# Splitting q and k of the first batch by quads of heads, in an attention and mixture-of-experts kernel

## Chip, cores and metric

The kernel runs on one core of one Trainium2 chip. The metric is the device time of one execution in microseconds (us). The kernel before was run three times: 785.95, 786.52 and 787.71 us, median 786.52.

## What is computed

The input is x of 4 batches, 1024 tokens and 128 columns, in float32. First comes an attention layer with 16 heads of 8 columns, then a mixture-of-experts layer with 8 experts (the two best are taken) and a shared one, each with a layer norm behind it.

```python
xn = _rms_norm(x, ln1_w)
q, k, v = [(xn @ W).reshape(B, S, HEADS, HEAD_DIM) for W in (Wq, Wk, Wv)]
q = _normalize_kq(q)            # q * rsqrt(sum(q * q) + 1e-6), per head
k = _normalize_kq(k)
attn = (einsum('bqhd,bkhd->bhqk', q, k) + bias) * scale
attn = softmax(where(causal, attn, -1000000.0))
y = einsum('bhqk,bkhd->bqhd', attn, v).reshape(B, S, E) @ Wo + x
y = relu(_rms_norm(y, ln2_w) @ W1) @ W2 + y
x = _layernorm(x + y)
x = _layernorm(x + moe(x))
```

(`moe`, and the list over q, k and v, stand here for longer lines of the reference.)

## The kernel before

**Rounds.** The program is written out by hand for five engines, each with its own queue, and they meet at semaphores alone. Rounds run from -1 to 4. In round v the scores of batch v are made (stage "b"), q, k and v of batch v+1 are prepared (`a_stage`), and batch v-1 goes through the layers behind the attention (`c_stage`). A round has 48 blocks. A block is a quad of 4 heads, a chunk of 512 queries and a tile of 128 keys; a quad has 12 blocks, so that quads 0 to 3 begin at blocks 0, 12, 24 and 36. The first four blocks of a quad are of its first chunk of queries, and their widths are 512, 384, 256 and 128 queries, as what lies behind the diagonal is left out; the other eight are of the second chunk. The table STAGES says behind which block each step of `a_stage` and `c_stage` stands.

**A block.** PE makes the four score matmuls of the block (L572), into five PSUM banks in turn, so that scores wait for the exponentials of five units before. VectorE (DVE) adds the bias near the diagonal (`near`, L1215 for one head, L1220 for two heads that share a bank); blocks 4, 5 and 6 of a quad have none. ScalarE (ACT) makes the exponentials (L856). PE multiplies them with v one block later (`pv`, L589). Behind the last block of a chunk DVE copies the sums out (`o_evacuate`, L1225), PE turns them (L601), and DVE divides by the row sums two blocks later (`o_normalise`, L1235 to L1241).

**q and k.** For each half of the tokens (4 of 8 tiles) DVE sums the squares that POOL made (`qk_ss`, L1094), takes three Newton steps to the reciprocal root (`qk_rs`, L1106 to L1117), multiplies q and k by it (`qk_n`, L1124) and splits the result into three bf16 parts of a 64-wide slot for each tile and head (`split`). A split has five steps: a cast (L1143), a subtraction (L1145), a cast (L1143), two subtractions (L1147 and L1148) and four copies of 32-bit words (L1153 to L1155). All but the last are followed by a wait for their own result (`linked`). The slots lie in `mem`; `sp` then turns them with DMA transposes (`stack`, L450), two for each quad and half of the tokens, k into `kt_mem` and q into `qt_mem`, and PE's first scores of a quad wait for all four of its transposes (semaphore `stacked`). Before, a split covers all 16 heads of a half, and `sp` waits for the split of a half only at quad 0:

```python
if g == 0:
    sp.wait_ge(qk_split, 2 * bb + half + 1)
```

In round -1, which prepares the first batch, no scores run beside. Its splits are placed by STAGES between the Newton steps of the second half and behind `qk_n` of the second half. Then follows round 0: scores of the first batch, and preparation of the second. In it DVE's queue holds, in the order in which it is written: `near` of the block, `o_evacuate` and `o_normalise` where due, then the steps of `a_stage`. POOL's squares of q and k in round 0 are L959, one in block 12 and one in block 16.

Of the kernel before, what the change touches and what calls it, by code (L numbers as in the profile page):

```python
# [14 lines left out]
P = 128  # L15
# [65 lines left out]
def later(b):  # L81

    return not (isinstance(b, int) and b == 0)
# [118 lines left out]
SPLIT_STEPS = 5  # L202
LINKS_A, LINKS_C = 35, 31
CONSTS = 6


def bass_postln_attention_moe(nc, x, ln1_w, wq, wk, wv, rel_bias, rel_bias_t, scale, wo, ln2_w, w1, w2, wr_t,
# [3 lines left out]
    with ExitStack() as ctx:  # L211
# [141 lines left out]
        qk_n_ready = sem("qk_n_ready")  # L353
        qk_split = sem("qk_split")
        stacked = [sem(f"stacked{g}") for g in range(QUADS)]
        v_copied = sem("v_copied")
# [447 lines left out]
        def _(act):  # L804
            def a_stage(bb, name, n):
# [6 lines left out]
                if name == "x_t":  # L812
                    if later(bb):
                        act.wait_ge(qk_split, 2 * bb)
# [243 lines left out]
        def _(dve):  # L1058
# [17 lines left out]
            def linked(ins, sem, bb):  # L1076

                links[sem] += 1
                ins.then_inc(sem, 1)
                dve.wait_ge(sem, (LINKS_A if sem is link_a else LINKS_C) * bb + links[sem])  # L1080

            def by_row(stat, n=TILES):
                return stat.unsqueeze(2).to_broadcast([P, n, E])

            def a_stage(bb, name, n):
                if name == "x_var":
                    links[link_a] = 0
                    dve.wait_ge(x_squared, bb + 1)
# [29 lines left out]
                elif name == "qk_n":  # L1118

                    dve.wait_ge(a_free, a_at(bb, "qkv", TILES - 1) + 1)  # L1120
                    if n or later(bb):
                        dve.wait_ge(qk_split, 2 * bb + n)
                    shape = [P, 2 * PAIRS, 2 * HALF, HD]
                    nc.vector.tensor_tensor(  # L1124
                        qk_n[:].rearrange("p s (g m) d -> p (s g) m d", g=PAIRS),
                        qkv[:, 0:2 * PAIRS, HALF * n:HALF * (n + 1), :].rearrange("p g t (h d) -> p g (t h) d", d=HD),
                        qk_rs[:].rearrange("p s g t h -> p (s g) (t h)").unsqueeze(3).to_broadcast(shape),
                        ALU.mult).then_inc(qk_n_ready, 1)
                elif name == "split":

                    half, step = n // SPLIT_STEPS, n % SPLIT_STEPS
                    rows_h = slice(HALF * HEADS * half, HALF * HEADS * (half + 1))
                    slots = qk_mem.bitcast(BF16).rearrange("p a (n g d) -> p a n g d", n=TILES * HEADS, d=HD)[:, :, rows_h]
                    words = qk_mem.bitcast(I32).rearrange(
                        "p a (n g d) -> p a n g d", n=TILES * HEADS, d=HD // 2)[:, :, rows_h]
                    rest = qk_n[:]
                    if step in (0, 2):
                        if step == 0:
                            dve.wait_ge(qk_n_ready, 2 * bb + half + 1)
                        if n == 0 and later(bb):  # L1140
                            for g in range(QUADS):
                                dve.wait_ge(stacked[g], STACKED * bb)
                        linked(nc.vector.tensor_copy(slots[:, :, :, step // 2, :], rest), link_a, bb)  # L1143
                    elif step == 1:
                        linked(nc.vector.tensor_tensor(rest, rest, slots[:, :, :, 0, :], ALU.subtract), link_a, bb)  # L1145
                    elif step == 3:
                        nc.vector.tensor_tensor(slots[:, 1, :, 6, :], rest[:, 1], slots[:, 1, :, 1, :], ALU.subtract)  # L1147
                        linked(nc.vector.tensor_tensor(slots[:, 0, :, 4, :], rest[:, 0], slots[:, 0, :, 1, :],  # L1148
                                                       ALU.subtract), link_a, bb)
                    else:  # L1150
                        n_th = HALF * HEADS
                        for low in (2, 4):
                            nc.vector.tensor_copy(words[:, 1, :, low:low + 2, :], words[:, 1, :, 0:2, :])  # L1153
                        nc.vector.tensor_copy(words[:, 0, :, 2:6:3, :], words[:, 0, :, 1:5:3, :])
                        nc.vector.tensor_copy(words[:, 0, :, 3:7:3, :],  # L1155
                                              words[:, 0, :, 0:1, :].to_broadcast([P, n_th, 2, HD // 2])).then_inc(qk_split, 1)
                    assert n < 2 * SPLIT_STEPS - 1 or links[link_a] == LINKS_A, links[link_a]
                elif name == "v_mean" and n == 1:
# [87 lines left out]
            def c_stage(bb, name, n):  # L1246
# [12 lines left out]
                elif name == "y_var":  # L1259
                    links[link_c] = 0  # L1260
                    dve.wait_ge(y_squared, bb + 1)
# [65 lines left out]
                elif name == "place":  # L1327
# [5 lines left out]
                    link(nc.vector.tensor_copy(at[:, 0, :], at[:, TILES, :]))  # L1333
                    assert links[link_c] == LINKS_C, links[link_c]
                elif name == "b2":
# [13 lines left out]
            def round_(v, a, b, c):  # L1349
                for i in range(NBLK):  # L1350
# [213 lines left out]
```

## Time and profile before

| what | value |
|---|---|
| three runs | 785.95, 786.52, 787.71 us |
| the profiled execution | 788.13 us, of which the span of its instructions is 786.2 us |
| PE matmul busy | 650.0 us (83%) |
| DVE busy | 505.1 us (64%), 1291 instructions |
| ACT busy | 482.3 us (61%) |
| POOL busy | 262.6 us (33%) |
| chain that ended last, by engine | PE 51%, DVE 24%, ACT 13%, issue 5%, DMA 3%, POOL 3% |

The profile was taken from one execution, whose own time is 1.6 us above the median of the three runs. Times in it are counted from the start of the span. A busy share is a mean over stages that have different limits, so for one edit the place of the edit has to be read: there the chain of waits tells which engine's work ended each wait, and the timeline of one engine shows its instructions in order with the idle time ahead of each.

### The profile page before, as it was taken

How to read it: one execution, taken by the hardware profiler on the slowest of the kernel's cores; microseconds unless marked ns; L12 is line 12 of the kernel's file. 1: busy time of each engine (PE TensorE's matmuls, PEld its weight loads, DVE VectorE, ACT ScalarE, POOL GpSimd, SP SyncE). 2: the span in 40 equal slices, each digit the busy share in tenths (PEclk: the TensorE clock that was granted, in tenths of full speed). 3: DMA queues.
4: the chain of work that ended last, by engine and by line, in shares of the span. 5: the costliest groups of instructions: out<-in, count | busy, mean ns of one | idle time of the engine just before them, and what ended most of it. 6: DMA issues, size and time to landing. Idle time of an engine off the chain costs nothing.

```text
span 786.2 us, 14475 instructions
## 1 busy us (share of the span) xinstructions
PE 650.0 (83%) x4811; PEld 351.5 (45%) x4811; DVE 505.1 (64%) x1291; ACT 482.3 (61%) x1108; POOL 262.6 (33%) x220
## 2 busy tenths in 40 slices
PE   4408978889999999998999999989998999999600
PEld 2202211233332433333333333647667999999600
DVE  3874788657898858898846577313353656665365
ACT  2108868888777778777778778442324555555315
POOL 3310110104204274204353030734431444444463
PEclk9758989999998999999989999999899999999955
DMA  7859001560020940010940000710011222222163
GB/s 192 102 101 160 1 1 28 82 107 1 1 29 1 141 103 1 1 28 1 175 68 2 1 1 1 214 57 0 28 46 50 68 67 64 67 64 68 52 209 107
DMA packets 108246, 48.94 MB, mean 62 GB/s; under 512 B 74183, under 2 KB 103410, under 8 KB 108178
## 3 DMA queue, kind: packets, MB, share of 16 engines
q1 hardware_dynamic: 103590, 39.09, 24.9%
q0 software_dynamic: 4352, 8.99, 3.4%
q8 instruction: 30, 0.49, 0.3%
q10 hardware_dynamic: 252, 0.19, 0.1%
q14 instruction: 22, 0.18, 0.1%
HBM read 20.00 MB, written 12.53 MB: 41 GB/s over the span
## 4 chain that ended last, share of the span: by engine, by line
PE 51%; DVE 24%; ACT 13%; issue 5%; DMA 3%; POOL 3%; SPq 1%; DVEq 0%; ACTq 0%; POOLq 0%
ACT probs L856 11%; PE ps L589 10%; PE ps L770 8%; PE ps L778 8%; PE ps L572 5%; PE ps L712 4%; PE ps L705 3%; PE ps L660 3%; DVE ps L1215 3%; PE ps L621 3%; PE ps L654 2%; DVE ps L1220 2%; POOL rows L1003 2%; DVE qk_n L1145 1%; DVE mem L1143 1%
## 5 line engine op out<-in xcount | busy, mean ns | idle before, releaser
L856 ACT ACTIVATE probs<-ps 128x512 f32<-128x512 f32 (+2 forms) x640 | 309.1, 573 | 117.0 <-DVE ps L1215 70.9
L589 PE MATMUL ps<-probs,v_one 128*9 128x512 f32 (+3 forms) x1536 | 168.1, 511 | 20.5 <-ACT probs L856 16.4
L572 PE MATMUL ps<-qt_mem,kt_mem 64*128 64x512 bf16 (+3 forms) x768 | 126.9, 341 | 39.1 <-DMA qt_mem<-mem 29.4
L1215 DVE TENSOR_TENSOR ps<-ps,mem 128x240 f32<-128x240 f32 (+1 forms) x320 | 100.1, 381 | 26.9 <-PE ps L572 26.2
L572 PEld LDWEIGHTS ps<-qt_mem,kt_mem 64*128 64x128 bf16 x768 | 32.6, 94 | 157.2 <-ACT probs L856 95.9
L1035 POOL DMA_INDIRECT picked<-kt_mem,qt_mem x72 | 69.6, 967 | 94.7 <-DVE kt_mem L1449 90.6
L1003 POOL DMA_INDIRECT rows<-stage,idx x64 | 62.8, 982 | 67.8 <-DVE idx L1332 49.5
L1220 DVE TENSOR_TENSOR ps<-ps,mem 128x256 f32<-128x256 f32 (+1 forms) x128 | 63.8, 543 | 33.2 <-PE ps L572 32.7
L589 PEld LDWEIGHTS ps<-probs,v_one 128*9 128x9 f32 x1536 | 23.7, 89 | 76.5 <-ACT probs L856 51.3
L1449 DVE TENSOR_SCALAR kt_mem<-ps,qt_mem 128x128 f32<-128x128 f32 x72 | 25.2, 350 | 49.3 <-PE ps L778 49.3
L890 ACT ACTIVATE mem<-ps,kt_mem 128x128 f32<-128x128 f32 x144 | 41.1, 371 | 25.6 <-PE ps L770 25.6
L842 ACT ACTIVATE probs<-ps,s_b 128x512 f32<-128x512 f32 x32 | 22.0, 688 | 46.2 <-PE ps L705 46.2
L923 POOL TENSOR_TENSOR v_one<-qkv,ones_f 128x256 f32<-128x256 f32 x16 | 11.2, 707 | 89.1 <-PE ps L589 88.2
L770 PE MATMUL ps<-mem,kt_mem 128*128 128x128 f32 x288 | 38.0, 275 | 0.0
L778 PE MATMUL ps<-kt_mem,mem 128*128 128x128 f32 x288 | 37.9, 275 | 0.0
L959 POOL TENSOR_TENSOR a_work<-qkv 128x1024 f32<-128x1024 f32 x8 | 18.3, 2284 | 57.9 <-ACT qkv L819 57.9
L982 POOL TENSOR_TENSOR y<-c_work 128x1024 f32<-128x1024 f32 x4 | 7.6, 1894 | 85.7 <-DVE c_work L1279 85.7
L660 PEld LDWEIGHTS ps<-w,h_t 128*128 128x128 f32 x256 | 30.1, 191 | 13.3 <-issue 8.4
L654 PE MATMUL ps<-c_t,w 128*128 128x512 f32 x64 | 33.8, 625 | 2.1 <-DVE y L1271 1.2
L712 PE MATMUL ps<-s_w,probs 128*128 128x128 f32 x256 | 32.1, 286 | 3.8 <-ACT probs L842 2.7
L770 PEld LDWEIGHTS ps<-mem,kt_mem 128*128 128x128 f32 x288 | 35.0, 192 | 0.0
L778 PEld LDWEIGHTS ps<-kt_mem,mem 128*128 128x128 f32 x288 | 35.0, 192 | 0.0
(193 smaller groups left out, 1053.1 us busy)
## 6 DMA issues: line engine op xcount, KB each, us to landing
qt_mem<-rows SPq DMA_DIRECT2D x72, 65.0 KB, 1.8
mem<-in_moe_w SPq DMA_DIRECT2D x2, 2048.0 KB, 15.8
xs<-in_x SPq DMA_DIRECT2D x4, 512.0 KB, 6.7
qt_mem<-picked SPq DMA_DIRECT2D x4, 512.0 KB, 5.8
kt_mem<-picked SPq DMA_DIRECT2D x4, 512.0 KB, 6.0
out<-xs SPq DMA_DIRECT2D x4, 512.0 KB, 3.2
mem<-bias_line SPq DMA_DIRECT2D x8, 240.0 KB, 9.1
picked<-kt_mem,qt_mem POOLq DMA_INDIRECT x72, 2.2
```

Source lines behind the costliest of these rows:

```text
L572: nc.tensor.matmul(ps[:, BANK_SCORES + unit % SCORE_SLOTS, cols], k_t[part, g, j // CT, at_k:at_k + P], q_t[part, g, qc, at_q + lo:at_q + ...
L589: mm = nc.tensor.matmul(ps[32 * h:32 * h + HD + 1, BANK_O, lo:CHUNK], v_one[:, 2 * g + h // 2, j, h % 2, :], probs[:, unit % PROB_SLOTS, a ...
L654: nc.tensor.matmul(bank, w_1[:, P * c:P * (c + 1)], c_t[:, CHUNK * half:CHUNK * (half + 1)], start=True, stop=True).then_inc(c_full, 1)
L660: last = nc.tensor.matmul(tile_cols(bank, t), h_t[:, c, P * t:P * (t + 1)], w_2[:, c, :], start=(c == 0), stop=(c == FC - 1))
L712: last = nc.tensor.matmul(tile_cols(ps[:, BANK_O, :], t), sh_h[:, c, P * t:P * (t + 1)], s_w2[:, c, :], start=(c == 0), stop=(c == FC - 1))
L770: last = nc.tensor.matmul(ps[:, k % HBUF, SLOTS * c:SLOTS * (c + 1)], x_w[k % WBUF][:, P * c:P * (c + 1)], x_xt[:, k % XTBUF, :], start=Tr ...
L778: last = nc.tensor.matmul(ps[:, 4 + k % 2, 0:E], x_h[:, k % HBUF, c, :], x_w[k % WBUF][:, HIDDEN + E * c:HIDDEN + E * (c + 1)], start=(c = ...
L856: nc.scalar.activation(probs[:, slot, cols], ps[:, bank, cols], ACT.Exp).then_inc(exp_done, 1)
L1003: nc.gpsimd.indirect_dma_start(out=rows, out_offset=bass.IndirectOffsetOnAxis(ap=idx[:, k, t:t + 1], axis=0), in_=stage[:, k, t, 0:ROW], i ...
L1035: nc.gpsimd.indirect_dma_start(out=picked, out_offset=bass.IndirectOffsetOnAxis(ap=x_rows[:, k, E:E + 1].bitcast(U32), axis=0), in_=x_y[:, ...
L1215: nc.vector.tensor_tensor(bank, bank, bias_near[:, first, off:off + hi - lo], ALU.add).then_inc(near_added, 1)
L1220: nc.vector.tensor_tensor(both, both, bias_near[:, first:first + 3:2, off:off + hi - lo], ALU.add).then_inc(near_added, 1)
```

## The change

For the first batch alone, the split is done by quads of heads: a quad of a half of the tokens has 16 of the 64 rows of heads and tiles that a half has. `qk_n` of the first batch no longer goes to the buffer `qk_n`, but for its two halves to `c_work` and `h_t`, which nothing else needs until round 1, so that it stays there. Quad 0 is split ahead of round 0 (10 steps: five for each half of the tokens). Quads 1, 2 and 3 are split inside round 0, two to six steps behind the `near`, `o_evacuate` and `o_normalise` of a block and ahead of its `a_stage` steps: in block 3 steps 0 and 1 of quad 1; in block 4 steps 2 to 5; in block 5 steps 6 to 9, and steps 0 and 1 of quad 2; in blocks 6 to 9 two steps of quad 2 each; in block 10 steps 0 and 1 of quad 3; in block 11 steps 2 to 5; in blocks 12 and 13 two each. `sp` waits ahead of each pair of transposes of the first batch for the split of that quad and half (`quad_split`). Batches 1 to 3 are split as before. Two waits on `qk_split` that guarded the buffer `qk_n` go for the first batch, and the counts of `link_a` and `link_c` run through.

```diff
+QUAD_STEPS = 2 * SPLIT_STEPS
+LATE_SPLITS = {i: [] for i in range(len(BLOCKS))}
+for quad, blocks in ((1, (3, 4, 4, 5, 5)), (2, (5, 6, 7, 8, 9)), (3, (10, 11, 11, 12, 13))):
+    for step in range(QUAD_STEPS):
+        LATE_SPLITS[blocks[step * len(blocks) // QUAD_STEPS]].append((quad, step))
...
+        first_n = [c_work[:].rearrange("p t e -> p (t e)"), h_t[:, 0:2, :].rearrange("p c s -> p (c s)")]
+        first_n = [m.rearrange("p (s n d) -> p s n d", s=2, d=HD) for m in first_n]
...
             def stack(bb, g, half):
-                if g == 0:
-                    sp.wait_ge(qk_split, 2 * bb + half + 1)
+                if bb == 0:
+                    sp.wait_ge(quad_split, 2 * g + half + 1)
+                elif g == 0:
+                    sp.wait_ge(qk_split, 2 * (bb - 1) + half + 1)
...
+            def split_step(step, rows_h, rest, done):
+                slots = qk_mem.bitcast(BF16).rearrange("p a (n g d) -> p a n g d", n=TILES * HEADS, d=HD)[:, :, rows_h]
...
+                if step in (0, 2):
+                    linked(nc.vector.tensor_copy(slots[:, :, :, step // 2, :], rest), link_a, 0)
...
+            def first_split(g, step):
+                half, step = step // SPLIT_STEPS, step % SPLIT_STEPS
+                if g == 0 and step == 0:
+                    dve.wait_ge(qk_n_ready, half + 1)
+                n = GROUP * HALF
+                rows_h = slice(HALF * HEADS * half + n * g, HALF * HEADS * half + n * (g + 1))
+                split_step(step, rows_h, first_n[half][:, :, n * g:n * (g + 1), :], quad_split)
...
-                        qk_n[:].rearrange("p s (g m) d -> p (s g) m d", g=PAIRS),
+                        (qk_n[:] if later(bb) else first_n[n]).rearrange("p s (g m) d -> p (s g) m d", g=PAIRS),
...
-                elif name == "split":
+                elif name == "split" and later(bb):
...
                             o_normalise(v, n)
+                    for quad, step in LATE_SPLITS[i] if b and v == 0 else ():
+                        first_split(quad, step)
                     for name, n in ORDER[i]:
...
             round_(-1, True, False, False)
+            for step in range(QUAD_STEPS):
+                first_split(0, step)
```

How the instructions stand now is best seen at two places, both on DVE.

On DVE at the end of round -1, before: `qk_n` of the second half of the first batch, its split over all 16 heads (64 rows of heads and tiles), the mean of v, and the first `near` of round 0.

```order
L1124 TENSOR_TENSOR qk_n<-qkv,qk_rs 128x1024
L1143 CAST mem<-qk_n 128x2x64x8
L1145 TENSOR_TENSOR qk_n<-qk_n,mem 128x1024
L1143 CAST mem<-qk_n 128x2x64x8
L1147 TENSOR_TENSOR mem<-qk_n,mem 128x64x8
L1148 TENSOR_TENSOR mem<-qk_n,mem 128x64x8
L1153 COPY mem<-mem 128x64x8 x2
L1154 COPY mem<-mem 128x64x2x4
L1155 COPY mem<-mem 128x64x2x4
L1162 TENSOR_SCALAR v_next<-ps 1x128
L1215 TENSOR_TENSOR ps<-ps,mem 128x240 x8
```

The same place in the changed program (line numbers are those of the changed kernel; L1162 there is `qk_n`, L1179 the mean of v, L1100 to L1112 the split, `c_work` the first half of the tokens and `h_t` the second):

```order
L1162 TENSOR_TENSOR h_t<-qkv,qk_rs 128x1024
L1179 TENSOR_SCALAR v_next<-ps 1x128
L1100 CAST mem<-c_work 128x2x16x8
L1102 TENSOR_TENSOR c_work<-c_work,mem 128x2x128
L1100 CAST mem<-c_work 128x2x16x8
L1104 TENSOR_TENSOR mem<-c_work,mem 128x16x8
L1105 TENSOR_TENSOR mem<-c_work,mem 128x16x8
L1110 COPY mem<-mem 128x16x8 x2
L1111 COPY mem<-mem 128x16x2x4
L1112 COPY mem<-mem 128x16x2x4
L1100 CAST mem<-h_t 128x2x16x8
```

The splits of both halves now stand behind both `qk_n`, at a quarter of the width, and the mean of v stands ahead of them.

On DVE in blocks 11 to 14 of round 0, in the changed program (L1237 and L1232 are `near`, L1242 is `o_evacuate`, L1132 is `qk_ss` of the second batch):

```order
L1237 TENSOR_TENSOR ps<-ps,mem 128x256 x2
L1100 CAST mem<-c_work 128x2x16x8
L1104 TENSOR_TENSOR mem<-c_work,mem 128x16x8
L1105 TENSOR_TENSOR mem<-c_work,mem 128x16x8
L1110 COPY mem<-mem 128x16x8 x2
L1111 COPY mem<-mem 128x16x2x4
L1112 COPY mem<-mem 128x16x2x4
L1100 CAST mem<-h_t 128x2x16x8
L1232 TENSOR_TENSOR ps<-ps,mem 128x240 x4
L1242 COPY o_s<-ps 128x512
L1102 TENSOR_TENSOR h_t<-h_t,mem 128x2x128
L1100 CAST mem<-h_t 128x2x16x8
```

The same stretch before, from the add of block 11 to the squares' sum of block 13 (L1094):

```order
L1220 TENSOR_TENSOR ps<-ps,mem 128x256 x2
L1215 TENSOR_TENSOR ps<-ps,mem 128x240 x4
L1225 COPY o_s<-ps 128x512
L1215 TENSOR_TENSOR ps<-ps,mem 128x240 x4
L1094 TENSOR_REDUCE qk_ss<-a_work 128x128
```

Where the add of block 11, the adds of block 12 and the copy of the sums followed each other directly, seven instructions of quad 3's split now stand ahead of the adds of block 12, and its subtraction and next cast behind the copy. On SP the order of the transposes is the same, but each of the first batch's eight pairs now has a wait of its own, where only the first two pairs had one.

## Rows read from the trace of the kernel before

**Rows 1.** Chain of waits, 54.8 to 60.5 us: start, us, what.
```profile
54.85 1.23 SPq L450
...
56.12 3.29 DMA qt_mem<-mem
...
59.45 1.04 PE ps L572 x4
```

**Rows 2.** Timeline of DVE, end of round -1: start, us, line, op, count.
```profile
35.32 0.69 DVE L1143 CAST mem<-qk_n 128x1024 bf16<-128x1024 f32 x1
...
37.31 1.22 DVE L1094 TENSOR_REDUCE qk_ss<-a_work 128x128 f32<-128x1024 f32 x1
...
42.27 0.69 DVE L1143 CAST mem<-qk_n 128x1024 bf16<-128x1024 f32 x1
...
43.98 0.69 DVE L1147 TENSOR_TENSOR mem<-qk_n,mem 128x512 bf16<-128x512 f32 x1
...
45.31 0.29 DVE L1109 TENSOR_TENSOR qk_step<-qk_rs 128x128 f32<-128x128 f32 x1
...
46.55 0.76 DVE L1153 COPY mem<-mem 128x512 int32<-128x512 int32 x2
47.23 0.42 DVE L1154 COPY mem<-mem 128x512 int32<-128x512 int32 x1
...
48.09 1.23 DVE L1124 TENSOR_TENSOR qk_n<-qkv,qk_rs 128x1024 f32<-128x1024 f32 x1
49.34 0.69 DVE L1143 CAST mem<-qk_n 128x1024 bf16<-128x1024 f32 x1
...
54.73 0.27 DVE L1162 TENSOR_SCALAR v_next<-ps 1x128 f32<-1x128 f32 x1
```

**Rows 3.** Timeline of SP's queue: the first two transposes.
```profile
48.01 1.36 SPq L450 DMA_TRANSPOSE kt_mem<-mem  x1
49.42 1.33 SPq L450 DMA_TRANSPOSE qt_mem<-mem  x1
```

**Rows 4.** Timeline of DVE in blocks 4 to 16 of round 0; brackets: idle before, releaser.
```profile
68.44 0.69 DVE L1225 COPY o_s<-ps 128x512 f32<-128x512 f32 x1 [1.46 <-PE ps L589]
71.74 0.17 DVE L1235 TENSOR_SCALAR o_rd<-ps 128x16 f32<-128x16 f32 x1 [2.60 <-PE ps L601]
...
73.57 0.83 DVE L1215 TENSOR_TENSOR ps<-ps,mem 128x112 f32<-128x112 f32 x4 [1.04 <-PE ps L572]
...
76.16 1.36 DVE L1215 TENSOR_TENSOR ps<-ps,mem 128x240 f32<-128x240 f32 x4 [0.44 <-PE ps L572]
78.47 1.36 DVE L1215 TENSOR_TENSOR ps<-ps,mem 128x240 f32<-128x240 f32 x4 [0.94 <-PE ps L572]
80.98 1.23 DVE L1220 TENSOR_TENSOR ps<-ps,mem 128x480 f32<-128x480 f32 x2 [1.15 <-PE ps L572]
82.82 0.77 DVE L1220 TENSOR_TENSOR ps<-ps,mem 128x256 f32<-128x256 f32 x2 [0.61 <-PE ps L572]
84.71 1.36 DVE L1215 TENSOR_TENSOR ps<-ps,mem 128x240 f32<-128x240 f32 x4 [1.13 <-PE ps L572]
...
89.36 1.23 DVE L1220 TENSOR_TENSOR ps<-ps,mem 128x480 f32<-128x480 f32 x2
...
96.79 1.23 DVE L1124 TENSOR_TENSOR qk_n<-qkv,qk_rs 128x1024 f32<-128x1024 f32 x1 [0.74 <-ACT qkv L819]
```

**Rows 5.** Timeline of ACT: exponentials of blocks 6 and 7, and of block 14.
```profile
72.06 4.03 ACT L856 ACTIVATE probs<-ps 128x512 f32<-128x512 f32 x8 [0.17 <-PE ps L572]
...
90.06 1.16 ACT L856 ACTIVATE probs<-ps 128x512 f32<-128x512 f32 x2 [0.84 <-DVE ps L1220]
```

**Rows 6.** Timeline of all engines: POOL's two squares, and the cast beside the second.
```profile
85.05 1.89 POOL L959 TENSOR_TENSOR a_work<-qkv 128x1024 f32<-128x1024 f32 x1 [7.58 <-ACT qkv L819]
...
96.83 2.93 POOL L959 TENSOR_TENSOR a_work<-qkv 128x1024 f32<-128x1024 f32 x1 [9.89 <-ACT qkv L819]
...
98.05 2.27 DVE L1143 CAST mem<-qk_n 128x1024 bf16<-128x1024 f32 x1
```

More of the change, by code:

```diff
@@ L354, in bass_postln_attention_moe @@
         qk_split = sem("qk_split")
+        quad_split = sem("quad_split")
         stacked = [sem(f"stacked{g}") for g in range(QUADS)]
@@ L812, in a_stage @@
                 if name == "x_t":
-                    if later(bb):
-                        act.wait_ge(qk_split, 2 * bb)
+                    if bb > 1:
+                        act.wait_ge(qk_split, 2 * (bb - 1))
                     nc.scalar.copy(x_t[:, CHUNK * n:CHUNK * (n + 1)], bank).then_inc(a_free, 1)
@@ L1079, in linked @@
                 ins.then_inc(sem, 1)
-                dve.wait_ge(sem, (LINKS_A if sem is link_a else LINKS_C) * bb + links[sem])
+                dve.wait_ge(sem, links[sem])
             def by_row(stat, n=TILES):
                 return stat.unsqueeze(2).to_broadcast([P, n, E])
+            def split_step(step, rows_h, rest, done):
+                slots = qk_mem.bitcast(BF16).rearrange("p a (n g d) -> p a n g d", n=TILES * HEADS, d=HD)[:, :, rows_h]
+                words = qk_mem.bitcast(I32).rearrange(
+                    "p a (n g d) -> p a n g d", n=TILES * HEADS, d=HD // 2)[:, :, rows_h]
+                if step in (0, 2):
+                    linked(nc.vector.tensor_copy(slots[:, :, :, step // 2, :], rest), link_a, 0)
+                elif step == 1:
+                    linked(nc.vector.tensor_tensor(rest, rest, slots[:, :, :, 0, :], ALU.subtract), link_a, 0)
+                elif step == 3:
+                    nc.vector.tensor_tensor(slots[:, 1, :, 6, :], rest[:, 1], slots[:, 1, :, 1, :], ALU.subtract)
+                    linked(nc.vector.tensor_tensor(slots[:, 0, :, 4, :], rest[:, 0], slots[:, 0, :, 1, :],
+                                                   ALU.subtract), link_a, 0)
+                else:
+                    n_th = rows_h.stop - rows_h.start
+                    for low in (2, 4):
+                        nc.vector.tensor_copy(words[:, 1, :, low:low + 2, :], words[:, 1, :, 0:2, :])
+                    nc.vector.tensor_copy(words[:, 0, :, 2:6:3, :], words[:, 0, :, 1:5:3, :])
+                    nc.vector.tensor_copy(words[:, 0, :, 3:7:3, :],
+                                          words[:, 0, :, 0:1, :].to_broadcast([P, n_th, 2, HD // 2])).then_inc(done, 1)
+            def first_split(g, step):
[5 more added lines that the diff above has]
+                split_step(step, rows_h, first_n[half][:, :, n * g:n * (g + 1), :], quad_split)
             def a_stage(bb, name, n):
                 if name == "x_var":
-                    links[link_a] = 0
                     dve.wait_ge(x_squared, bb + 1)
@@ L1120, in a_stage @@
                     dve.wait_ge(a_free, a_at(bb, "qkv", TILES - 1) + 1)
-                    if n or later(bb):
-                        dve.wait_ge(qk_split, 2 * bb + n)
+                    if bb > 1 or later(bb) and n:
+                        dve.wait_ge(qk_split, 2 * (bb - 1) + n)
                     shape = [P, 2 * PAIRS, 2 * HALF, HD]
                     nc.vector.tensor_tensor(
-                        qk_n[:].rearrange("p s (g m) d -> p (s g) m d", g=PAIRS),
+                        (qk_n[:] if later(bb) else first_n[n]).rearrange("p s (g m) d -> p (s g) m d", g=PAIRS),
                         qkv[:, 0:2 * PAIRS, HALF * n:HALF * (n + 1), :].rearrange("p g t (h d) -> p g (t h) d", d=HD),
@@ L1128, in a_stage @@
                         ALU.mult).then_inc(qk_n_ready, 1)
-                elif name == "split":
+                elif name == "split" and later(bb):
                     half, step = n // SPLIT_STEPS, n % SPLIT_STEPS
[L1132 to L1157, printed above, removed]
@@ L1158, in a_stage @@
+                    if step == 0:
+                        dve.wait_ge(qk_n_ready, 2 * bb + half + 1)
+                    if n == 0:
+                        for g in range(QUADS):
+                            dve.wait_ge(stacked[g], STACKED * bb)
+                    split_step(step, slice(HALF * HEADS * half, HALF * HEADS * (half + 1)), qk_n[:], qk_split)
                 elif name == "v_mean" and n == 1:
@@ L1259, in c_stage @@
                 elif name == "y_var":
-                    links[link_c] = 0
                     dve.wait_ge(y_squared, bb + 1)
@@ L1333, in c_stage @@
                     link(nc.vector.tensor_copy(at[:, 0, :], at[:, TILES, :]))
-                    assert links[link_c] == LINKS_C, links[link_c]
                 elif name == "b2":
```

1 line of the change is left out of this document (removed).

## The prediction

> **What bounds the kernel now.** I read the page first. PE is busy for most of the span, but the second slice line shows the stretch from 20 to 59 us with PE nearly idle and VectorE (DVE) full: that is round -1, in which q and k of the first batch are made and no scores run yet. So I read the chain of waits there. DVE's instructions are on it one behind the other until the split of the second half ends; then come the issue of a transpose, the landing of the last one, and PE's first scores at 59.45 us [rows 1]. Whatever DVE saves ahead of that, the scores start earlier by, as long as the transposes follow at once.
>
> Then I read DVE's timeline in blocks 3 to 16 of round 0, since the saved work goes there. Here the reader is to look at the brackets: DVE has eight idle pieces between the copy of the sums in block 4 and the adds of block 12, 1.46, 2.60, 1.04, 0.44, 0.94, 1.15, 0.61 and 1.13 us, all ended by PE, and none ahead of the adds of block 14 [rows 4]. That is 9.4 us in which DVE could do something else. But a late add is paid for: ACT makes the exponentials of blocks 6 and 7 with no pause, eight in 4.03 us, and in block 14 it already stands idle for 0.84 us until DVE has added the bias [rows 5]. Behind DVE's in-order queue wait ACT's exponentials, behind these PE's next scores, which need the bank, and its products with v.
>
> The two are of about the same size, so the sum has to be made block by block.
>
> **Price of the small steps.** No row shows a step of 16 rows, so I bound it. A quarter of the full step is the least it can cost, the full step the most. Between them, two sizes of one operation give a line. Copies and casts: 0.69 us for 1024 elements and 0.42 for 512, so 0.15 and 0.53 ns per element; subtractions and products: 1.23 for 1024 and 0.29 for 128, so 0.16 and 1.05 ns per element [rows 2]. A waited-for result adds some 0.04; without a wait the next instruction starts 0.08 before the end (two copies of 0.42 take 0.76) [rows 2]. So, for a quad of one half of the tokens:
> - cast of 256 elements: 0.33
> - subtraction of 256: 0.46
> - second cast: 0.33
> - two subtractions of 128: 0.21 + 0.33 = 0.54
> - four copies of 128: 4 x 0.14 = 0.56
>
> Together 2.22 us, where the split of a whole half took 5.5: four quads cost 8.9 in its place. I take this line because the runs of 8 elements and their strides are those of the full step, so that only the length differs. The ends are 1.4 (a quarter) and 5.5.
>
> **What is removed from round -1.** Of the first half's split: the cast and subtraction from 35.32 to 37.31 (1.99), the second cast at 42.27 (0.73), the subtractions from 43.98 to 45.31 (1.33), the copies from 46.55 to 48.09 (1.54): 5.59 us. Of the second half's: from 49.34 to 54.85 [rows 1, 2], 5.51 us. All of it is on the chain. Without it `qk_n` of the second half gives way at 49.34 - 5.59 = 43.75. The mean of v (0.27), which stood behind the last copy and beside the transposes, now comes ahead: 44.0. The first half of quad 0 is ready 2.22 + 0.08 later, at 46.3, the second at 48.5. From there SP sets the pace: it issues a transpose every 1.41 us [rows 3], so its four start at 46.3, 47.7, 49.1 and 50.5. The last lands 3.29 after its issue [rows 1], at 53.8, and the scores start then: **5.6 us earlier**. POOL's square that blocks DVE in round -1 starts on a sum of DVE's own and moves with it; I cost it at nothing. The waits taken from ACT and DVE (`qk_split`) had ended long before and cost nothing. The other 12 transposes are issued later than now but ahead of need: quad 1 is split in block 5 and first read in block 12, and quad 3's last pair is issued right behind block 13 and lands 1.4 + 3.3 us later, while the split of the second batch that overwrites its slots stands behind `qk_n` of block 16, which comes 7.4 us after the adds of block 14 [rows 4].
>
> **What round 0 gets.** Six times 2.22, 13.3 us, on a DVE with 9.4 idle. Block by block, steps against the idle piece that follows them:
> - block 3: 0.79 fits in 1.46, all of it ahead of the copy of the sums, which still waits for PE.
> - blocks 4 and 5: 1.76 + 1.89 + 0.79 = 4.44 against 2.60, 1.84 late.
> - block 6: 0.87 against 1.04, so the adds of block 7 are 1.67 late. ACT has no pause there, so **1.67** is lost.
> - block 7: 0.89 against 0.44, **0.45**.
> - block 8: 0.79 against 0.94, nothing; block 9: 1.10 against 1.15, nothing.
> - block 10: 0.79 against 0.61, **0.18**.
> - block 11: 1.76 against 1.13, **0.63**.
> - blocks 12 and 13: 0.79 + 1.10 against nothing, **1.89**, since the adds of block 14 and the exponentials behind them wait for DVE alone already.
>
> That is 4.82. In four of these places a pause is filled, and an instruction that depends on nothing starts 0.08 before the one ahead ends: 0.3 off, so **4.5 us** are lost. Once lost it stays lost: from block 14 to `qk_n` of block 16 DVE has only the 0.74 us that it waits for ACT [rows 4], and what ACT does then hangs on the late adds.
>
> **POOL's square in block 12** is the term I could not settle. A cast of 0.69 us took 2.27 where POOL's square ran beside it; it ended 0.56 behind the square's end (96.83 + 2.93) [rows 6], as if it had waited for all of it. The adds on PSUM beside the other square took their usual 1.36 for four [rows 4, 6]. In the change a cast of quad 3 (its step 5, block 11) starts some 2.1 us after the adds of block 11 start (0.66 for these, then 0.33, 0.54 and 0.56), and the square started 2.23 after them [rows 4, 6]. By the rows the cast is just ahead, and I take no cost; behind the square it would wait 1.9 us. The Trainium skill states in SBUF — State Buffer, section Who interferes with whom, that VectorE and GpSimd share a port pair as an exclusive lock: the operation that starts first holds it to its end and the other fully blocks. The trace's 2.27 us agrees. By that rule the sum is the one or the other, never something between.
>
> **Sum.** -5.6 + 4.5 = -1.1 us. The profiled execution took 788.13 us, so 787.0 for one like it. It stands 1.6 above the median of the runs, 786.52; against that the forecast is **785.4 us**. What a measurement of this kernel can tell from no change is about 0.2%, 1.6 us: 784.95 to 788.09 is "the same".
>
> **Rivals.**
> - *The lock falls the other way.* Place: the cast in block 11; price 1.9 us on the adds of block 12, which have no pause left; it decides if POOL's square starts before the cast. For it: the two starts are 0.1 us apart in my sum. Against: the order by rows. -1.1 + 1.9 = +0.8: **787.3 us**, slower than before. Chance 0.25. The chip's rule for it is the one named above.
> - *The small steps are cheaper.* At a quarter of the full step half a quad costs 1.4. Then what is lost is 0.2 in blocks 4 and 5, 0.1 in block 7 and 1.2 in blocks 12 and 13, 1.5 us, and the scores start 6.4 earlier: -4.9, 781.6. The line through two sizes speaks against so much; half way, -3.0, **783.5 us**. Chance 0.18.
> - *The small steps are dearer.* If what writes to the strided slots does not shrink with the length, half a quad costs more than 2.22; at 3.45, half way from a quarter to a whole, blocks 3 to 13 get 6 x 1.23 = 7.4 us more on a DVE without pauses, and the start loses 1.2: -1.1 + 8.6 = +7.5, **794.0 us**. Against: same runs, same strides. Chance 0.10.
> - *The scores do not start as early as DVE and SP allow*, because something else that the first adds or products need is late. POOL and the loads are done by then as I read the trace. If half the gain is missed: +1.7, **788.2 us**. Chance 0.05.
>
> **Numbers.** The forecast's case has the rest, 0.42; its own range is 784.2 to 786.6, one block's misjudgment either way, and a third of it (0.13) lies below 784.95. Faster: these 0.13 and nearly all of the cheaper steps (0.17), 0.30. Slower: the dearer steps (0.10), the upper end of the lock case (0.03) and half of the late start (0.02), 0.15. The same has what is left, 0.55. The range is 783.0 to 788.0: it leaves out the dearer steps, the lower part of the cheaper ones (0.07) and a little of the late start, just under 0.2 in all.
>
> **What would show it.** The first scores near 53.8 us; casts of 256 elements near 0.29 us each, subtractions near 0.43; DVE with hardly a pause from block 5 to block 14, and ACT waiting for DVE in front of blocks 7, 8, 12 and 14; `qk_n` of block 16 about 1 us earlier than 96.79, and everything behind it shifted by the same. In block 11 the cast at 0.3 us or at 2. It is wrong if the pauses of PE in round 0 show up in rounds 1 to 3, if the first scores still start after 56 us, or if the adds are late without ACT's exponentials being late.

## The result, and the profile after

The changed kernel takes 785.40 us (median of 20 runs, 783.24 to 787.30); the kernel before takes 787.29 us in the runs beside it and those shown ahead (20 runs, 784.84 to 790.29). The ratio is 0.9974, with a 95% interval of 0.9964 to 0.9983: about 2.0 us, or 0.26%, faster (1.9 between the medians), just past the 0.2% that a measurement of this kernel can tell from no change. The forecast, 785.4 us, was the same number, but for a smaller gain: 1.1 us, from a median of three runs that stood 0.8 below that of the 20. That the two times agree to 0.1 us is luck. "Within 0.2%" was given 0.55 and "faster" 0.30; the result lies in the second, and its interval (0.17% to 0.36%) reaches into the first.

The profiled execution took 785.07 us, its span 783.2 us. By the page DVE is busy 511.3 us in 1345 instructions, PE 648.3 us, ACT 482.0 us; of the chain that ended last PE has 47%, DVE 27%, ACT 12%.

The chain of waits at the start of round 0, after (start, us, what), which answers to [rows 1]:

```profile
42.68 1.22 DVE h_t L1162
...
46.30 1.36 SPq L459
47.67 0.05 issue
47.72 1.33 SPq L459
49.05 0.04 issue
49.09 1.34 SPq L459
50.43 0.04 issue
50.47 3.39 DMA qt_mem<-mem
53.86 0.05 issue
53.90 1.04 PE ps L581 x4
```

DVE now frees SP at 46.30, and from there SP's four issues and the landing of the last are the chain, as the working had it: the first scores stand at 53.90 instead of 59.45.

The timeline of DVE, after (line numbers shift: L1232 and L1237 are `near`, L1242 `o_evacuate`, L1162 `qk_n`); it answers to [rows 4]:

```profile
44.02 0.27 DVE L1100 CAST mem<-c_work 128x256 bf16<-128x256 f32 x1
44.33 0.43 DVE L1102 TENSOR_TENSOR c_work<-c_work,mem 128x256 f32<-128x256 f32 x1
...
46.19 0.29 DVE L1100 CAST mem<-h_t 128x256 bf16<-128x256 f32 x1
...
54.64 1.36 DVE L1232 TENSOR_TENSOR ps<-ps,mem 128x240 f32<-128x240 f32 x4 [6.18 <-PE ps L581]
...
63.32 0.69 DVE L1242 COPY o_s<-ps 128x512 f32<-128x512 f32 x1 [0.50 <-PE ps L598]
68.29 0.17 DVE L1252 TENSOR_SCALAR o_rd<-ps 128x16 f32<-128x16 f32 x1
...
69.84 0.83 DVE L1232 TENSOR_TENSOR ps<-ps,mem 128x112 f32<-128x112 f32 x4
...
77.57 1.23 DVE L1237 TENSOR_TENSOR ps<-ps,mem 128x480 f32<-128x480 f32 x2 [0.35 <-PE ps L581]
...
81.88 1.36 DVE L1232 TENSOR_TENSOR ps<-ps,mem 128x240 f32<-128x240 f32 x4
...
88.36 1.22 DVE L1237 TENSOR_TENSOR ps<-ps,mem 128x480 f32<-128x480 f32 x2
...
96.58 1.23 DVE L1162 TENSOR_TENSOR qk_n<-qkv,qk_rs 128x1024 f32<-128x1024 f32 x1 [0.79 <-ACT qkv L828]
```

Half a quad takes 2.17 us (44.02 to 46.19). Behind block 4's copy, as far as block 14, only the adds of block 10 still have a bracket, where there were seven (the eighth idle piece stands ahead of that copy, and shrinks from 1.46 to 0.50): DVE hardly pauses. Counted from the copy of the sums in block 4 (68.44 before, 63.32 after), DVE's work is late by:

| work | o_rd | block 7 | 8 | 9 | 10 | 11 | 12 | 13 | 14 |
|---|---|---|---|---|---|---|---|---|---|
| measured, us | 1.67 | 1.39 | 1.73 | 1.46 | 1.71 | 1.79 | 2.29 | 3.18 | 4.12 |
| worked out ahead, without the 0.3 | 1.84 | 1.67 | 2.12 | 2.12 | 2.12 | 2.30 | 2.93 | 3.72 | 4.82 |

The add of block 14 comes 1.0 us earlier than before (88.36 against 89.36). But `qk_n` of block 16 comes only 0.2 earlier (96.58 against 96.79). ACT, PE and the stretches around block 14 with PE's granted clock in them (last but two column) say why:

```profile
82.33 2.06 ACT L865 ACTIVATE probs<-ps 128x512 f32<-128x512 f32 x4 [0.76 <-DVE ps L1232]
89.06 1.16 ACT L865 ACTIVATE probs<-ps 128x512 f32<-128x512 f32 x2 [2.33 <-DVE ps L1237]
```

```profile
90.22 0.88 PE L630 MATMUL ps<-w_qkv,qk_n 128*128 128x384 f32 x2 [2.60 <-DVE o_tok L1258]
91.03 0.28 PE L581 MATMUL ps<-qt_mem,kt_mem 64*128 64x128 bf16 x4
91.25 0.62 PE L598 MATMUL ps<-probs,v_one 128*9 128x256 f32 x8
91.80 1.65 PE L630 MATMUL ps<-w_qkv,qk_n 128*128 128x384 f32 x2
```

```profile
88.40:91.80 3.40, 1.58 (x15) 0.53 (x15) 3.20 (x11) 1.74 (x3) 0.00 (x0) 0.99 0.79 149
91.80:95.20 3.40, 3.40 (x19) 1.07 (x16) 2.42 (x10) 2.43 (x6) 0.00 (x0) 0.51 0.00 0
95.20:98.00 2.80, 2.80 (x20) 0.80 (x20) 1.97 (x3) 2.80 (x7) 1.38 (x1) 1.00 0.00 0
```

The same two places before, PE's first product behind block 14 and its granted clock:

```profile
91.22 0.89 PE L621 MATMUL ps<-w_qkv,qk_n 128*128 128x384 f32 x2 [1.11 <-DVE o_tok L1241]
```

```profile
91.80:95.20 3.40, 3.40 (x29) 1.06 (x28) 3.10 (x11) 2.75 (x7) 0.00 (x0) 1.00 0.00 0
```

ACT waits 2.33 us for the adds of block 14 instead of 0.84 [rows 5]. PE, whose next product for q, k and v shares a bank with the strips that DVE divides by the row sums, waits 2.60 us for `o_tok` (1.11 before). Then its granted clock is 0.51 from 91.8 to 95.2 us, the level of 1.2 GHz (such a piece is called a low stretch below), and two products with the weights take 1.65 us where two at full clock take 0.88. Before the change the clock is at 1.00 there.

### The profile page after: what moved, and what is told of

Its sections match the earlier page's. It is cut to its first block, busy times and chain, and to the rows that moved or that the text cites. A ratio compares the mean times of both kernels' runs of the same rounds, so it can differ in the third digit from the quotient of the medians.

```text
span 783.2 us, 14533 instructions
## 1 busy us (share of the span) xinstructions
PE 648.3 (83%) x4811; PEld 351.2 (45%) x4811; DVE 511.3 (65%) x1345; ACT 482.0 (62%) x1108; POOL 261.3 (33%) x220
## 4 chain that ended last, share of the span: by engine, by line
PE 47%; DVE 27%; ACT 12%; issue 5%; DMA 3%; POOL 3%; DVEq 1%; SPq 1%; ACTq 0%; POOLq 0%
ACT probs L865 10%; PE ps L598 9%; PE ps L779 7%; PE ps L787 7%; PE ps L581 4%; DVE ps L1232 3%; PE ps L721 3%; PE ps L714 3%; PE ps L630 2%; PE ps L663 2%; PE ps L669 2%; DVE ps L1237 2%; POOL rows L1012 2%; DVE mem L1100 2%; PE ps L610 1%
## 5 line engine op out<-in xcount | busy, mean ns | idle before, releaser
L598 PE MATMUL ps<-probs,v_one 128*9 128x512 f32 (+3 forms) x1536 | 165.4, 503 | 22.0 <-ACT probs L865 18.4
L1232 DVE TENSOR_TENSOR ps<-ps,mem 128x240 f32<-128x240 f32 (+1 forms) x320 | 100.1, 381 | 24.4 <-PE ps L581 23.4
L1237 DVE TENSOR_TENSOR ps<-ps,mem 128x256 f32<-128x256 f32 (+1 forms) x128 | 63.7, 543 | 30.8 <-PE ps L581 29.9
L630 PE MATMUL ps<-w_qkv,qk_n 128*128 128x384 f32 x64 | 32.3, 610 | 4.8 <-DVE o_tok L1258 4.0
```

The lines of the kernel that those rows point to most:

```text
L598: mm = nc.tensor.matmul(ps[32 * h:32 * h + HD + 1, BANK_O, lo:CHUNK], v_one[:, 2 * g + h // 2, j, h % 2, :], probs[:, unit % PROB_SLOTS, a ...
L630: nc.tensor.matmul(bank[:, 0:3 * E], x_t[:, P * n:P * (n + 1)], w_qkv[:], start=True, stop=True).then_inc(a_full, 1)
L1232: nc.vector.tensor_tensor(bank, bank, bias_near[:, first, off:off + hi - lo], ALU.add).then_inc(near_added, 1)
L1237: nc.vector.tensor_tensor(both, both, bias_near[:, first:first + 3:2, off:off + hi - lo], ALU.add).then_inc(near_added, 1)
```

## The experiments

"Line" below is the table of blocks in the change, `LATE_SPLITS`. The kernels ran in three series of four, each with its own runs of the kernel before, whose medians are 787.1, 786.8 and 787.1 us; ratios are to these.

**The changed kernel again**, unaltered.

> The changed kernel once more, unaltered. Theory A (the time follows the sum block by block up to block 14, and what the profile shows behind it are low stretches of TensorE's granted clock that differ from execution to execution): first scores within 0.2 us of 53.90, the add of block 14 within 0.3 us of 88.36, but the low stretch at 91.8 to 95.2 us need not be there; without it qk_n of block 16 lies near 95.8 instead of 96.58. The ratio to before lies between 0.996 and 0.9985. Rival B (the low stretch at 91.8 belongs to the change: the wait of block 14 brings it every time): it is there again, within 0.5 us, and qk_n of block 16 lies near 96.6 again.

785.47 us, ratio 0.9969 (0.9953 to 0.9986). The wait is 2.60 us again, and the low stretch is there and twice as long:

```profile
90.89 1.62 PE L630 MATMUL ps<-w_qkv,qk_n 128*128 128x384 f32 x2 [2.60 <-DVE o_tok L1258]
```

`qk_n` of block 16 lies at 98.53, and everything from the first scores (54.15) on is later; the add of block 14, at 89.04, misses its 0.3 us too. For the clock behind block 14 rival B holds in kind: the low stretch is there again. Its numbers are missed as well: the stretch begins at 90.3, inside the wait, instead of 91.8, and `qk_n` was to lie near 96.6.

**Quad 1 ahead of the rounds**, where DVE idled 6.18 us ahead of block 0's adds.

```diff
-for quad, blocks in ((1, (3, 4, 4, 5, 5)), (2, (5, 6, 7, 8, 9)), (3, (10, 11, 11, 12, 13))):
+for quad, blocks in ((2, (5, 6, 7, 8, 9)), (3, (10, 11, 11, 12, 13))):
...
-            for step in range(QUAD_STEPS):
-                first_split(0, step)
+            for quad in range(2):
+                for step in range(QUAD_STEPS):
+                    first_split(quad, step)
```

> Quad 1 is split ahead of the rounds too, in the 6.2 us that DVE stands idle between the split of quad 0 and the adds of block 0 (48.46 to 54.64 in the changed kernel); quads 2 and 3 stay where the change puts them. Theory A (each late add of DVE is paid for, block by block): the first scores stay at 53.9; the 1.84 us by which blocks 4 and 5 run over no longer exist, so only the two steps of quad 2 in block 5 (0.8) and those of block 6 (0.9) stand against 2.6 and 1.04 us of idle, and the 1.67 us lost at block 7 come back. The add of block 14 moves from 88.36 to about 86.7, and the time is 1.5 to 1.7 us below the changed kernel's (about 783.7 against 785.4). Rival B (late adds are absorbed by the five banks and the time is decided elsewhere): the add of block 14 moves by under 0.5 us and the time stays within 0.5 us of the changed kernel's.

783.82 us, 1.65 below the repeat; ratio to before 0.9956 (0.9942 to 0.9970). From block 4's copy (63.40) to block 14's add (87.00) it takes 23.60 us instead of 25.04: 1.44 back, where 1.67 was expected. Theory A holds; the wait of 2.60 us stays.

**Quads 2 and 3 fitted to the idle pieces**, quad 1 ahead as there.

```diff
+for quad, blocks in ((2, (1, 1, 3, 3, 3, 4, 4, 5, 5, 5)), (3, (6, 6, 6, 8, 8, 8, 9, 9, 10, 11))):
```

> Quad 1 ahead of the rounds as in the run before this one; the 10 steps of quad 2 go behind blocks 1, 1, 3, 3, 3, 4, 4, 5, 5, 5 and those of quad 3 behind blocks 6, 6, 6, 8, 8, 8, 9, 9, 10, 11, so that each block gets about what DVE idles there; blocks 12 and 13 get nothing. Theory A: of the 4.5 us lost in round 0 some 4 come back: block 14's add near 84.5 to 85, time 4.0 to 4.5 us below the changed kernel's (about 781.2), ratio to before near 0.9925 to 0.9935. Rival B (the loss of round 0 is not where the idle pieces are, or what is won by block 14 is lost again behind block 16): block 14's add earlier, but the time within 1 us of the changed kernel's.

779.44 us, 6.0 below the repeat; ratio to before 0.9905 (0.9890 to 0.9921). DVE and PE at the ends of the stretch:

```profile
62.34 0.69 DVE L1242 COPY o_s<-ps 128x512 f32<-128x512 f32 x1
...
83.33 1.23 DVE L1237 TENSOR_TENSOR ps<-ps,mem 128x480 f32<-128x480 f32 x2
...
90.75 1.23 DVE L1162 TENSOR_TENSOR qk_n<-qkv,qk_rs 128x1024 f32<-128x1024 f32 x1 [0.73 <-ACT qkv L828]
```

```profile
85.19 0.89 PE L630 MATMUL ps<-w_qkv,qk_n 128*128 128x384 f32 x2 [1.11 <-DVE o_tok L1258]
```

From the copy to block 14 it takes 20.99 us, against 20.92 before the change: what round 0 lost is back. The gain is larger than theory A's 4.0 to 4.5, which had no term for what follows block 14: the wait is 1.11 again, no low stretch follows, and to `qk_n` it takes 7.42 us.

**All quads ahead of round 0**: no block in the line, and `range(4)` for `range(2)` above.

> All four quads are split ahead of round 0, nothing in its blocks. It measures the price of the six half quads and the cover ahead of block 0. Theory A (2.22 us for half a quad, so 13.3 us in one piece behind quad 0): first scores still at 53.9, since SP's first four transposes wait for quad 0 alone; DVE is free at 48.46 + 13.3 = 61.8 instead of 54.64, so the adds of block 0 come about 7.1 us later, 1.5 us later than before the change; round 0 then runs like the kernel before, and the time is about 1.5 us above before's (ratio near 1.002). Rival B (DVE's start is not what counts, as the exponentials of quad 0 catch up): the time is at or below the changed kernel's, ratio 0.995 to 0.998.

787.20 us, ratio 1.0003 (0.9990 to 1.0016): neither theory's number, nearer to A. The ends of the half quads and the first adds:

```profile
47.28 0.22 DVE L1112 COPY mem<-mem 128x128 int32<-128x128 int32 x1
...
60.39 0.22 DVE L1112 COPY mem<-mem 128x128 int32<-128x128 int32 x1
60.52 3.03 DVE L1232 TENSOR_TENSOR ps<-ps,mem 128x240 f32<-128x240 f32 x8
```

Six half quads take 13.11 us, 2.185 each: the price of the small steps. The adds of blocks 0 and 1 follow in 3.03 us without the pause of 0.45 between them, and the copy of block 4 comes at 69.55, 1.1 later than before the change; from it to block 14 it takes 20.92. At `qk_n` of block 16 this trace is still 1.1 us behind (97.89 against 96.79), which speaks for theory A; that the runs show only 0.1 is not explained by these stretches. In the traces the rest is won behind block 16, where this one takes 686.0 us and those of the kernel before 687.4 to 689.4.

**Quad 3 earlier**: blocks 8, 9, 10, 10, 11 instead of 10, 11, 11, 12, 13 in the line, nothing else.

> The changed kernel with the steps of quad 3 placed in blocks 8 to 11 (two each in 8 and 9, four in 10, two in 11) instead of 10 to 13; the work and its number of steps are the same, quads 1 and 2 stay. In the changed kernel and in its repeat, PE's wait for o_tok in block 14 grew from 1.11 to 2.60 us, and a low stretch of its clock of 3.4 or 6.8 us followed; with quads 2 and 3 placed earlier, or all quads ahead, the wait was 1.11 and no low stretch followed. Theory A (what is put into blocks 12 and 13 sets that wait, and the clock falls behind a wait of that size): the wait is back at 1.1, there is no low stretch between 88 and 97 us, from the add of block 14 to qk_n of block 16 it takes 7.4 us as before the change instead of 8.2 (and 9.5 in the repeat), while the adds of blocks 9 to 12 are later, so that up to block 14 about as much is lost (4.0 to 4.6 us from block 0's adds). The time is 0.8 to 1.5 us below the changed kernel's. Rival B (the low stretch comes from the later rounds' pattern and only by chance fell here): it is there again at 88 to 97 us, or the time is within 0.4 us of the changed kernel's.

783.45 us, ratio to before 0.9959 (0.9943 to 0.9975), against 0.9974 and 0.9969 of the changed kernel: by these 0.8 to 1.2 us below it, though the intervals overlap. So the trace has to tell the theories apart, and theory A's signs are all in it:

```profile
87.01 1.23 DVE L1237 TENSOR_TENSOR ps<-ps,mem 128x480 f32<-128x480 f32 x2
...
94.44 1.23 DVE L1162 TENSOR_TENSOR qk_n<-qkv,qk_rs 128x1024 f32<-128x1024 f32 x1 [0.74 <-ACT qkv L828]
```

```profile
87.40:90.80 3.40, 2.29 (x23) 0.83 (x16) 3.20 (x12) 1.95 (x4) 0.00 (x0) 1.00 0.00 0
90.80:94.20 3.40, 3.21 (x24) 0.88 (x26) 2.66 (x9) 3.31 (x8) 0.00 (x0) 1.00 0.00 0
```

PE's wait is 1.11 us, the clock stays at 1.00, and from block 14 to `qk_n` it takes 7.43 us. The steps are the same, and about as much is lost up to block 14 (33.31 us from block 0's adds, 33.72 in the changed kernel, 29.17 before), so it is what stood in blocks 12 and 13 that made the wait.

**The kernel before, twice more** (its second and third trace), and **the changed kernel a third time**.

> The kernel before once more, unaltered, for its trace. In the profiled executions the time from qk_n of block 16 to the end of the span is 689.4 us before the change, and 686.6, 686.1, 685.4, 686.8 and 686.0 with the five other kernels, whose instructions behind block 16 are the same. Theory A (chance: the first trace of before had more low stretches of TensorE's clock than most, 38 us of them between block 16 and the last long one): here it takes 686 to 687.5 us, with fewer of them. Rival B (something in rounds 0 to 3 of the kernel before is slower in every execution): it takes 688.5 us or more again.

> The kernel before a third time, for its trace. From the ten traces so far, the time from qk_n of block 16 to the end of the span goes with the sum of the low stretches of TensorE's clock in it (those ahead of the long last one): 17 us of them with 685.3, 24 with 686.1 to 686.7, 27 with 687.4, 31 with 687.9, 38 with 688.7 to 689.4; a line of 682.3 + 0.18 a us of low clock. Theory A (nothing in rounds 0 to 3 behind block 16 differs between the two kernels but that): the time is on the line within 0.5 us. Rival B: before the change it lies over the line by 0.8 us or more.

> The changed kernel a third time, for its trace. Theory A: PE's wait in block 14 is 2.6 us again and a low stretch of 3.4 or 6.8 us follows it, as in both traces so far; behind block 16 the time is on the line of 682.3 + 0.18 a us of low clock within 0.5 us. Rival B: the wait is there without a low stretch, so that chance decides it.

785.97, 786.24 and 784.25 us. Starts in the six traces, the end of the span, and the sum of the stretches at the lower clock between `qk_n` of block 16 and the long last one:

| trace | first scores | block 4's copy | block 14's add | qk_n of 16 | end | low, us |
|---|---|---|---|---|---|---|
| before | 59.45 | 68.44 | 89.36 | 96.79 | 786.2 | 41.0 |
| before, second | 58.97 | 68.32 | 89.24 | 96.66 | 784.0 | 27.3 |
| before, third | 59.18 | 68.53 | 89.45 | 96.87 | 784.4 | 34.1 |
| after | 53.90 | 63.32 | 88.36 | 96.58 | 783.2 | 23.9 |
| after, second | 54.15 | 64.00 | 89.04 | 98.53 | 784.6 | 23.9 |
| after, third | 53.61 | 63.02 | 88.06 | 96.30 | 782.3 | 23.9 |

From block 4's copy to block 14 it takes 20.92 us in each trace before and 25.04 in each after. Behind block 16 the second trace of before took 687.4 us, its first 689.4: chance, as theory A had it. The third took 687.5, 0.9 under the line of 682.3 + 0.18 a us of low clock, so theory A's 0.5 is missed, but on the side away from rival B. The third trace after has the wait of 2.60 us and 3.4 us of low clock behind it, and lies 0.6 under the line, so the 0.5 is missed there too.

**The cast and POOL's square.** In the changed kernel the cast of block 11 starts 0.09 us ahead of the square:

```profile
81.56 0.29 DVE L1100 CAST mem<-h_t 128x256 bf16<-128x256 f32 x1
81.65 1.95 POOL L968 TENSOR_TENSOR a_work<-qkv 128x1024 f32<-128x1024 f32 x1 [7.04 <-ACT qkv L828]
```

Two kernels put a memset of a scratch buffer ahead of this cast, or behind it; a third put the cast between the adds of block 12:

```diff
+                if g == 3 and step == SPLIT_STEPS:
+                    nc.vector.memset(c_t[:, 0:384], 0.0)
```

> A memset of 384 elements a row of a scratch buffer (about 0.45 us) on DVE ahead of step 5 of quad 3, the cast that in the changed kernel starts 0.09 us ahead of POOL's square. Theory A (the one that starts first holds the other up to its end): the cast now starts behind the square and takes about 1.8 us (0.29 + what is left of the square, 1.89 less 0.4) instead of 0.29; the adds of block 12 come some 1.9 us later than in the changed kernel, against their distance from the adds of block 11 of 2.39. Rival B (DVE and POOL do not hold each other up in this form): the cast takes 0.29 again and the adds of block 12 come only 0.45 later.

> The control to the run before: the same memset behind that cast instead of ahead of it. By both theories the cast takes 0.29 us and starts ahead of the square. Theory A: the memset is then the one that is held up: it starts behind the square's start, lasts until the square's end (about 2 us), and the adds of block 12 come about 1.9 us later as well, unless it starts while the cast still holds the square off, when it takes its 0.45 and nothing else is added. Rival B: 0.45 us later and no more in either case.

Ahead, 788.38 us:

```profile
80.40 2.29 POOL L968 TENSOR_TENSOR a_work<-qkv 128x1024 f32<-128x1024 f32 x1 [7.04 <-ACT qkv L828]
80.42 0.38 DVE L1118 MEMSET c_t<- 128x384 f32 x1
80.71 0.23 DVE L1100 CAST mem<-h_t 128x256 bf16<-128x256 f32 x1
```

The cast takes 0.23, as rival B said, though by the trace it starts 0.31 us into the square; theory A's 1.8 did not come. The square is 0.40 longer, as much as the memset had still to run from the square's start (80.40 to 80.80). If it was the memset that held the square up, DVE had the first turn although its start is recorded 0.02 us later; this run does not settle it. Behind, 788.27 us: cast 0.29, square 1.95, and the memset, which starts 0.35 us into the square, 0.38 as in the run before; the adds of block 12 come 0.41 later. That is rival B's number again. The test that keeps everything but adds on PSUM away from the square's start:

```diff
                         if b and IS_NEAR[unit]:
                             near(v, unit)
+                            if a and v == 0 and unit == UNITS_TO[12] - 3:
+                                first_split(3, SPLIT_STEPS)
...
-                        first_split(quad, step)
+                        if (quad, step) != (3, SPLIT_STEPS):
+                            first_split(quad, step)
```

> The changed kernel with step 5 of quad 3 (the cast that starts 0.09 us ahead of POOL's square) placed between the second and the third of the four adds of block 12, so that it starts some 0.5 us behind the square's start, with nothing of DVE's but adds on PSUM in between. Theory A (what starts first holds the other to its end): the cast takes about 1.4 us (the 1.89 of the square less 0.5) instead of 0.29, the last two adds of block 12 come more than 1 us late, and the square keeps its 1.89. Rival B (this pair does not hold each other up; the memset run, where the cast took 0.23 beside the square, was no accident): the cast takes 0.3 or less again, and the square 1.9 to 2.3.

```profile
81.23 0.72 DVE L1232 TENSOR_TENSOR ps<-ps,mem 128x240 f32<-128x240 f32 x2
81.32 1.89 POOL L968 TENSOR_TENSOR a_work<-qkv 128x1024 f32<-128x1024 f32 x1 [7.04 <-ACT qkv L828]
...
81.86 1.50 DVE L1100 CAST mem<-h_t 128x256 bf16<-128x256 f32 x1
83.40 0.73 DVE L1232 TENSOR_TENSOR ps<-ps,mem 128x240 f32<-128x240 f32 x2
```

785.96 us. The cast starts 0.54 us into the square, ends 0.15 behind its end, and takes 1.50 instead of 0.29; the square keeps its 1.89, and the last two adds come 4.24 us behind those of block 11, 1.2 more than in the changed kernel (3.03). Theory A holds here: the square, which starts first, holds the cast to its end. That is the lock of the Trainium skill (SBUF — State Buffer, section Who interferes with whom), and the 1.50 us agree with it. With the cast first, as in the changed kernel, the square is hardly touched: 1.95 us instead of 1.89, though the last 0.20 us of the cast lie inside it.

**The fit, once more.** 24 steps ahead of round 0, the other 16 by hand:

```diff
+AHEAD = 24
+for k, block in enumerate((1, 1, 1, 3, 3, 4, 4, 4, 5, 5, 6, 6, 8, 8, 9, 10)):
+    LATE_SPLITS[block].append(divmod(AHEAD + k, QUAD_STEPS))
...
+            for k in range(AHEAD):
+                first_split(*divmod(k, QUAD_STEPS))
```

> As the run with quads 2 and 3 fitted to DVE's idle pieces, but with 24 of the 40 steps ahead of round 0 (quads 0 and 1, four steps of quad 2, which fit in the 1.80 us that DVE still idled ahead of block 0's adds), and the other 16 behind blocks 1, 1, 1, 3, 3, 4, 4, 4, 5, 5, 6, 6, 8, 8, 9, 10. Theory A: the 0.5 us still lost between block 0's adds and block 14's add (29.66 against 29.17 before the change) go too: 29.2 to 29.3, PE's wait in block 14 stays at 1.1 us with no low stretch behind it, and the time is 0.3 to 0.5 us below that run's, about 779.0, ratio to before 0.989 to 0.991. Rival B (the idle pieces are filled as far as the banks let them): 29.6 or more, and no lower time.

779.35 us, ratio to before 0.9903 (0.9883 to 0.9923): not to be told from the first fit. From block 4's copy to block 14 it takes 20.91 us (20.99 there), so nothing is lost in that stretch any more. Counted from block 0's adds, though, it is 30.25, where 29.2 was expected: the clock was low until 62.4, 9.2 us beyond the first scores (6.6 in the first fit), and block 4's copy, which waits for PE, came 0.7 later. By its numbers (29.6 or more, and no lower time) it is rival B that holds, though not for its reason: theory A had no term for the low clock ahead of block 4.

## Why the prediction held where it did, and where it did not

By the means of three traces each, with the prediction's terms beside them:

| stretch | predicted, us | measured, us |
|---|---|---|
| to the first scores | -5.6 | -5.3 |
| first scores to block 4's copy | 0 | +0.3 |
| block 4's copy to block 14's add | +4.5 | +4.1 |
| block 14's add to qk_n of block 16 | 0 | +1.2 |
| behind that | 0 | -1.9 |
| sum | -1.1 | -1.5 |

(Three executions each, so the sum differs from the 2.0 of all runs by what executions differ.)

- **The start** held, step by step: the small steps cost 2.17 to 2.185 us a half quad for 2.22, SP's queue sets the pace from 46.30, and the scores start within 0.4 us of the sum (53.6 to 54.15 for 53.8).
- **The loss in round 0** held in place and size. It is late work of DVE, block by block: three other placements of the same steps come out near the sum (1.4 us back for 1.7 with quad 1 ahead, 4.1 for 4 with the first fit, 4.1 lost for 4.0 to 4.6 with quad 3 earlier). It was 0.4 too high. The table of blocks shows where the working and the trace part: it is 0.2 less at `o_rd` already, and in block 9, for which the working has nothing, 0.27 us of the delay came back. How much of that is cheaper steps (2.17 for 2.22), and how much steps that overlap in more places than were counted, was not separated.
- **The lock** held, in its order and its price: the cast was ahead by 0.09 us and took 0.29, and put behind the start of the square it took 1.50. Luck had a part in the order, as a sum with 0.1 us between the two starts can't decide it.
- **"Once lost it stays lost" failed.** From block 14 to `qk_n` of block 16 another 0.8, 2.1 and 0.8 us go in the three traces. The step looked at DVE and ACT there, and not at PE: the wait for `o_tok` grew from 1.11 to 2.60 us, and PE ran at the lower clock behind it. Six traces have the wait of 2.60 us (the changed kernel's three, quad 1 ahead, and the two with a memset), each with 3.4 or 6.8 us of low clock in or behind it; the cast inside the square has a wait of 1.85, with 3.4 us of low clock behind it and 3.4 ahead of it. Seven have 1.11 (before three times, both fits, quad 3 earlier, all ahead) and no low clock in blocks 12 to 16. Quad 3 placed earlier shows that what stands in blocks 12 and 13 makes the wait, and that the low clock goes with it. That the wait is what lowers the clock is not shown apart, and neither is what each of the two costs.
- **The term that had no step** is the last: behind block 16 the changed kernel's traces are 1.9 us shorter, with 23.9 us of low clock against 34.1 in the mean. At 0.18 us for one of low clock that is 1.8, so the clock accounts for it. Part of that is chance: the other kernels' traces, with the same instructions there, lie from 17 to 38 us. But not all, as the mean granted clock of whole runs shows: 0.9293 in 46 runs of the kernel before, 0.9336 in 27 of the changed one. As the lower clock is half of the upper, that is some 7 us less of it in a run, and in the traces the stretches ahead of `qk_n` of block 16 and the long last one are alike before and after (36 and 45 us in the mean). So the estimate is that 7 us of low clock less, or 1.2 us of time, belong to the change; what in it brings them is open. This gain and the loss at block 14 nearly cancel, and the predicted time came out for that reason as well: for this part, that is luck.

The rivals: the other order of the lock, cheaper or dearer steps and a late start are each shown not to be what happened, by the rows above. One sum among them has a slip: with steps of 3.45 us the second half of quad 0 would be ready at 51.0 and the start would lose 1.9 us, not 1.2, which makes that rival 794.7 us.

## What to carry to other kernels

Work moved under an engine that others wait for is paid for piece by piece: compare each step with the idle piece that follows it in the same block, not sums of busy time, and place it by that; here the same 40 steps, placed by the idle pieces, gain 7.5 us instead of 2. When late work lengthens a wait of PE, look at its granted clock behind that wait as well. And take several traces before a difference of 0.2% is explained: two stretches here, from block 14 to `qk_n` and from there to the end, differ by 1.3 and 2.1 us between executions of one kernel.

## What the runs showed of the hardware beyond that

In fourteen traces the time from `qk_n` of block 16 to the end went with the low stretches of PE's clock in it, 685.3 us with 17 us of them and 689.4 with 38 to 41, about 0.18 us for each us. A memset that started 0.35 us into POOL's square took 0.38 us and the square 1.95, while one that started 0.02 us behind the square took 0.38 as well and went along with a square 0.40 longer; whether a memset takes part in the lock these runs do not settle.
